# Moving the expert counting of chunks 0 and 1 to earlier places in the instruction streams

## The edit

On VectorE, in the stage in which chunk 3 is encoded and chunk 2 softmaxed (w == 1), the routing of chunk 0 moves ahead of chunk 3's norms, its `places` move from behind chunk 2's softmax maximum to ahead of the square of the pattern, and its shares follow. On TensorE the counting matmuls of chunk 0 take the place of the encode between the two pattern halves, and the encode follows the second half; the banks for the counting change with it. In the next stage `places(1)` goes between the second and third amplitude step of chunk 2. The shares of chunks 1 and 3 come behind the rows.

```diff
--- before.py
+++ after.py
@@ -745,10 +745,10 @@
             return transpose_x, first_step, second_step, step, other_steps
 
         def places_bank(m):
-            return 7 if m == 0 else 5
+            return 5
 
         def counts_bank(m):
-            return 0 if m == 0 else 4
+            return 3 if m == 0 else 4
 
         def logits_bank(r):
             return 5 if r == NCHUNK - 2 else 1
@@ -1410,16 +1410,18 @@
                 project(f)
                 if f + 1 < NCHUNK:
                     moments(f + 1, st, mv, rt, var1)
-                norms(f)
-                encode(f)
                 if w == 1:
                     groups()
                     groups_chosen()
                     experts_picked(0)
-                    shares_of(0)
+                norms(f)
+                encode(f)
                 if w is not None:
                     amplitudes(w, 2)
                     amplitudes(w, 3)
+                if w == 1:
+                    places(0)
+                    shares_of(0)
                 if f + 1 < NCHUNK:
                     one_over_deviation(f + 1, rt, std, rstd, std1)
                     sign_values(f)
@@ -1429,8 +1431,6 @@
                 entangle(f, 0, "k")
                 pattern_less_max(b)
                 controls(f, 1)
-                if w == 1:
-                    places(0)
                 entangle(f, 1)
                 if w == 1:
                     controls(f, 2)
@@ -1485,10 +1485,12 @@
             groups()
             groups_chosen()
             experts_picked(NCHUNK - 3)
-            shares_of(NCHUNK - 3)
-            for k in range(4):
-                amplitudes(NCHUNK - 2, k)
+            amplitudes(NCHUNK - 2, 0)
+            amplitudes(NCHUNK - 2, 1)
             places(1)
+            amplitudes(NCHUNK - 2, 2)
+            amplitudes(NCHUNK - 2, 3)
+            shares_of(1)
             owners(0)
             pattern_square(NCHUNK - 1)
             pattern_max(NCHUNK - 1)
@@ -1520,11 +1522,11 @@
             groups_chosen()
             hidden(2, 0)
             experts_picked(NCHUNK - 1)
-            shares_of(NCHUNK - 1)
             hidden(3, 1)
             slots(3)
             hidden(4, 0)
             rows_of_slots(3)
+            shares_of(3)
             hidden(5, 1)
             owners(1)
             tile_columns(1)
@@ -1764,6 +1766,8 @@
                             .then_inc(z_ps[w], 2)
                         continue
                     pe.wait_ge(state_ready[w], f * 6 + 2 * k)
+                    if f == NCHUNK - 1 and k == 1:
+                        pe.wait_ge(place_ready, 1)
                     t.matmul(bank[bk][:, :], maps[:, k, 0, :], sx[:, :], start=True, stop=False)
                     t.matmul(bank[bk][:, :], maps[:, k, 2, :], sy[:, :], start=False, stop=True)\
                         .then_inc(z_ps[w], 1)
@@ -1808,8 +1812,6 @@
                 pe.wait_ge(ex_ready, b * 4 + 4)
                 if has_before(b):
                     pe.wait_ge(mix_ready, b)
-                if b == 2:
-                    pe.wait_ge(place_ready, 1)
                 for g in range(4):
                     for a in range(2):
                         ins = t.matmul(bank[7][32 * g:32 * g + 32, 0:P], pair_sum[:, 16 - 16 * a:48 - 16 * a],
@@ -1877,7 +1879,6 @@
                 bk = bank[places_bank(m)]
                 if m == 0:
                     pe.wait_ge(tri_ready, 1)
-                    pe.wait_ge(mix_ready, 2)
                 elif m == 1:
                     pe.wait_ge(state_ready["k"], NCHUNK * 6)
                 else:
@@ -1919,9 +1920,11 @@
                 if b is not None:
                     pattern(b, 0)
                 if w is not None:
-                    encode(f)
+                    places(0) if w == 1 else encode(f)
                 if b is not None:
                     pattern(b, 1)
+                if w == 1:
+                    encode(f)
                 entangle(f, 0)
                 if b is not None:
                     pattern_max(b)
```

## The program it belongs to

```python
x = x + attention(layernorm(x))            # 2 x 1024 tokens, 128 wide
def route(x):                              # per token
    scores = sigmoid(x @ gate_w.T)
    choice = scores + gate_bias
    groups = top4(sum(top2(choice in 8 groups)))
    topk = top8(where(group chosen, choice, 0))
    share = scores[topk] / sum(scores[topk]) * 2.5
h = layernorm(x)
x = x + sum_over_topk(share * expert(h)) + shared_mlp(h)
```

## The kernel as it stood

| what | before |
|---|---|
| time, median of 3 | 513.22 us |
| the profiled execution's own time | 511.43 us |
| its span | 509.5 us |
| PE busy | 424.7 us (83%) |
| VectorE (DVE) busy | 351.1 us (69%) |
| GpSimd (POOL) busy | 294.0 us (58%) |
| ScalarE (ACT) busy | 272.1 us (53%) |

### One profiled run, no edit

The page is one execution under the profiler, slowest core; times in us unless marked ns, Lnnn a source line. Parts: engine busy times, 40 slices in busy tenths (PEclk is TensorE's granted clock), DMA queues, the critical chain, the costliest instruction groups (busy, mean ns, idle before and its releaser), DMA issues.

```text
span 509.5 us, 12164 instructions
## 1 busy us (share of the span) xinstructions
PE 424.7 (83%) x3688; PEld 347.4 (68%) x3689; DVE 351.1 (69%) x1003; ACT 272.1 (53%) x500; POOL 294.0 (58%) x361
## 2 busy tenths in 40 slices
PE   5494899899979995847527889999999999999980
PEld 2242854693669454837226779999999999999550
DVE  6887446495859998952962945988766666667772
ACT  5882547466665664033205557788656666665110
POOL 8830212023020077777777777777777777777775
PEclk9599579858995899656756999999999999999995
DMA  8239939858896129679865457777776777764333
GB/s 199 52 141 211 249 108 315 156 86 301 290 224 153 42 84 248 125 172 307 269 174 177 147 158 232 236 234 221 228 237 223 226 231 230 226 216 134 115 88 88
DMA packets 107996, 96.20 MB, mean 189 GB/s; under 512 B 34482, under 2 KB 82866, under 8 KB 107954
## 3 DMA queue, kind: packets, MB, share of 16 engines
q1 hardware_dynamic: 94290, 61.95, 46.5%
q0 software_dynamic: 12800, 33.57, 20.0%
q10 hardware_dynamic: 864, 0.14, 0.2%
HBM read 44.25 MB, written 51.38 MB: 188 GB/s over the span
## 4 chain that ended last, share of the span: by engine, by line
PE 60%; DVE 15%; DMA 12%; ACT 5%; issue 4%; SPq 3%; POOL 1%; DVEq 0%
PE bank L658 15%; PE bank L678 11%; PE bank L1783 7%; PE bank L639 5%; PE bank L669 5%; DMA kbd<-k_strips 4%; PE bank L1763 3%; DMA yin<-y_rows 2%; DMA y_rows<-mix 2%; DMA q_strips<-wall 2%; PE bank L1841 2%; DMA vbd<-slot_rows,rows 1%; DVE wall L1114 1%; PE bank L1851 1%; PE bank L1861 1%
## 5 line engine op out<-in xcount | busy, mean ns | idle before, releaser
L106 POOL DMA_INDIRECT slot_rows<-xn,rows x128 | 125.8, 983 | 65.8 <-issue 38.1
L431 POOL DMA_INDIRECT vbd<-slot_rows,rows x128 | 123.1, 962 | 39.0 <-issue 30.2
L658 PE MATMUL bank<-wall,amp 128*128 x512 | 89.7, 319 | 4.5 <-DVE sh_hid L524 2.3
L658 PEld LDWEIGHTS bank<-wall,amp 128*128 128x128 f32 x512 | 78.6, 194 | 6.0 <-issue 6.0
L932 POOL DMA_DIRECT2D slot_rows<-pos_rw x32 | 17.4, 579 | 90.5 <-ACT wall L1560 56.7
L678 PE MATMUL bank<-wall,amp 88*128 x512 | 67.7, 275 | 0.5 <-DVE qs L530 0.5
L524 DVE TENSOR_TENSOR sh_hid<-ex,bank 128x176 f32<-128x176 f32 x128 | 42.4, 336 | 35.7 <-ACT ex L450 28.9
L678 PEld LDWEIGHTS bank<-wall,amp 88*128 88x128 f32 x512 | 62.3, 192 | 1.2 <-issue 1.2
L441 ACT ACTIVATE amp<-bank 128x512 f32<-128x512 f32 x64 | 38.1, 596 | 32.7 <-PE bank L639 31.9
L1783 PEld LDWEIGHTS bank<-qs,kbd 128*32 128x32 f32 x1024 | 46.3, 204 | 9.8 <-DMA kbd<-k_strips 8.1
L1783 PE MATMUL bank<-qs,kbd 128*32 128x16 f32 x1024 | 46.8, 247 | 7.0 <-DMA kbd<-k_strips 7.0
(11 more groups left out here) (270 smaller groups left out, 693.5 us busy)
## 6 DMA issues: line engine op xcount, KB each, us to landing
slot_rows<-pos_rw POOLq DMA_DIRECT2D x32, 512.0 KB, 5.5
kbd<-slot_rows SPq DMA_DIRECT2D x64, 256.0 KB
slot_rows<-qs SPq DMA_DIRECT2D x64, 256.0 KB
wall<-in_wpack SPq DMA_DIRECT2D x22, 256.0 KB
q_strips<-wall SPq DMA_DIRECT2D x16, 256.0 KB
qs<-q_strips SPq DMA_DIRECT2D x16, 256.0 KB, 5.5
k_strips<-wall SPq DMA_DIRECT2D x8, 256.0 KB
kbd<-k_strips SPq DMA_DIRECT2D x16, 128.0 KB, 6.5
```

The lines of the kernel that those rows point to most:

```text
L106: g.indirect_dma_start(out=slots_d[m // 2][:, :], out_offset=at_k, in_=xn2[:, i, :], in_offset=None)\
L431: nc.gpsimd.indirect_dma_start(out=back[:, m % BACK, :], out_offset=None, in_=slots_d[q // 2][:, :], in_offset=at_k).then_inc(here, 16)
L658: ins = t.matmul(bank[bk + n // 2][:, n % 2 * 2 * NI:(n % 2 + 1) * 2 * NI], slot_xT[:, r4 % 2, n * P:(n + 1) * P], up_cols[:, :, bass.ds(a ...
```

## Expected

GpSimd's scatters and gathers were taken to bound the end; chunk 2's rows, some 4.3 us later less 1.9 us of slack, would end it 2.4 us later. Forecast 515.5 us, 8 in 10 between 511.0 and 518.5.

## Measured

The kernel needs nearly the same time, 0.43% more.

The changed kernel takes 514.86 us (median of 20 runs, 511.58 to 517.53), the kernel before 512.56 us in the same comparison (20 runs, 510.96 to 514.88). The ratio is 1.0043, with a 95% interval of 1.003 to 1.0056: 2.2 us slower. The profiled execution of the changed kernel has a span of 513.1 us, against 509.5 us.

The account below looks back on a forecast made before the run.

Parts of the forecast that it names:

- GpSimd end 2.4 us later: At GpSimd's end: chunk 2's rows some 4.3 us later, less 1.9 us of slack, delay its end by 2.4 us.
- GpSimd's chain bounds the time: GpSimd's 128 scatters and 128 gathers, 1.27 us each and 326 us in all from 178.82, reach 505, close to the span.
- VectorE's sum over the squares of chunk 2's pattern would slip: On VectorE: counting, and ScalarE's copies and gains, ahead of the sum push it from 168.47 to about 172.5, 4 us late.
- taking the counting out behind it would return 1.7 us: Behind the pattern sum: removing the counting there returns only some 1.7 us, leaving net about 2.3 us later.
- the split of the amplitude steps would add 2 us at the circuit sum: Chunk 1's counting between chunk 2's amplitude steps delays the circuit sum by about 2 us more.
- the forecast of 4.3 us: Chunk 2's rows come some 4.3 us later, from about 2.3 us net and about 2 us at the circuit sum.
- chunk 2's rows had 1.9 us of slack: Before chunk 2's scatters: rows land at 258.4, scatters come at about 260.3, so 1.9 us caps the gain.
- The strongest way to the other side: Delays stay hidden under the pattern matmuls and GpSimd cashes 1.9 us: 511.3 us; faster by over 0.2% was given 0.23.

## Afterwards

### Why the prediction was right in size, and where its steps were off

The time came out as forecast: 2.2 us slower (ratio 1.0043, 1.003 to 1.0056), where 2.3 us over the 513.22 us of before was predicted. The main cause of the measured outcome, that starting GpSimd 7.9 us earlier made nothing faster, is the one that was named: GpSimd scatters and gathers without slack, and the rows of later chunks, above all chunk 2's, come too late for it, so that the earlier start is lost again. In the profiles chunk 2's rows are ready at 263.13 instead of 258.37 and GpSimd stands idle for 6.85 us in front of them, and for 3.71 us in front of chunk 1's; its scatters of chunk 2 begin at 263.88 instead of 262.31, although those of chunk 0 began 7.9 us earlier. With GpSimd alone held up by 4.4 us of memsets ahead of chunk 2, the kernel before took 0.79% more (0.5 to 1.09), 4.1 us. The changed kernel with the shares of chunk 3 put back, in which the rows stay late and the last gather is quick again, was still 0.41% and 0.25% slower in two comparisons (1.0003 to 1.0079 and 0.9998 to 1.0053).

That the loss came to just the 2.2 us of the forecast is in good part luck. The two profiled executions differ by 1.3 us before the change acts, so the delays are also counted from the first VectorE operation of the stage that encodes chunk 3 (146.50 before, 147.83 after). Counted so, chunk 2's scatters began only 0.24 us late and the last gather 0.85 us late, where the sum had GpSimd end 2.4 us later, and 1.4 us more came from a slow last gather that no step had. Step by step:

- That GpSimd's chain bounds the time: right as far as the last gather's start. After its first scatter the kernel before has no gap over 0.5 us on GpSimd up to the last gather at 504.59, and 4.4 us of memsets put there delayed that gather by 4.3 us. How long the last gather takes is not in the chain.
- That VectorE's sum over the squares of chunk 2's pattern would slip from 168.47 to about 172.5, 4 us, by counting on VectorE and gains on ScalarE ahead of it: right in kind. It started at 172.89; VectorE was done with the shares at 172.85 and ScalarE with the squares at 172.62, so either alone would have held it up. Counted from the stage's start the slip is 3.1 us.
- That taking the counting out behind it would return 1.7 us, net 2.3 us later: mis-sized. Counted from the stage's start TensorE's pattern of chunk 3 began 2.6 us later than before (209.03 against 205.15), so 0.5 us was returned. In two more kernels with the same order up to there it began 3.9 us later (chunk 3's shares put back) and 4.7 us later (the amplitude split taken out), and nothing was returned.
- That the split of the amplitude steps would add 2 us at the circuit sum (TensorE's sum over chunk 2's amplitudes, on which its output and routing hang): not shown as an addition. In the changed kernel the sum ended 6.2 us later and the pattern began 3.9 us later, a difference of 2.3. But with the split taken out of the changed kernel the sum was as late, 4.8 us from the stage's start against 4.9 with it, and chunk 2's rows 3.9 us late against 3.4. With the split and the moved shares in the kernel before, without the changed stage, the sum was 3.7 us and the rows 4.1 us late, and that kernel took 0.34% more, where nothing was expected of it. So either part by itself made chunk 2's rows about 4 us late, and the two together no more: the forecast of 4.3 us as a sum of both was near the measured lateness by luck. Why they do not add up stays open.
- That chunk 2's rows had 1.9 us of slack: mis-sized. It was worked out from a pace of 1.27 us for each scatter; the 65th scatter of the kernel before in fact starts at 262.31 and the rows are ready at 258.37, which is 3.9 us. Where GpSimd waits for rows of chunk 2, 0.75 us pass from the rows to the scatter (263.13 to 263.88), so 3.2 us of that could be used. The rows came 4.8 us late, 3.4 by the stage's start, and GpSimd lost 1.6 us at chunk 2's first scatter, 0.24 by the stage's start.
- Missing: TensorE's end. With the shares of chunk 3 behind its rows, one of the first expert groups is held up: TensorE waits 2.42 us, its granted clock falls (0.83 in the mean between 300 and 320 us, 1.00 before), and its last product ends at 503.89 instead of 494.95. The last gather then took 4.05 us from its start to its add, against 2.63, 1.4 us that no step of the prediction had. With the products of one expert group done six times, which made TensorE's end 7.1 us late without a late row, the last gather was slow too (3.89 us), and the kernel took 0.15% more (0.9995 to 1.0036). With chunk 3's shares moved alone TensorE's end was 5.2 us late, the last gather quick, and the kernel lost nothing measurable (0.9992, 0.9962 to 1.0021).

How the 2.2 us divide between the late rows and the slow end stays open. By the times, the kernel with late rows and a quick last gather measured 0.25 to 0.41%, the one with TensorE late and no late row 0.15%, with intervals that overlap; by the one pair of profiles, the slow last gather is the larger part, 1.4 us against 0.85. No run had late rows and TensorE's end as before. Why the last gather is slow is not shown either. Stores of the output and a pile of adds stand beside it, but no run took those away, and in the changed kernel without the amplitude split 14 adds stood beside it too, behind a TensorE as late, and it took 2.88 us.

The strongest way to the other side, that the delays would stay hidden under the pattern's matmuls and GpSimd would cash its slack, did not come about: the pattern of chunk 3 itself began 3.9 us later, 2.6 counted from the stage's start.

### What to carry to other kernels

When one engine works through a fixed list of jobs in order, the earliest job's start is worth only as much as the smallest slack of all later ones; write down for each job when its input is ready and when the engine would reach it, read the latter from the job's own line and not from a mean pace, and move the input with the least slack first. An engine whose busy share is 57% can be that engine. And when work is moved off the path, look at what stands behind its new place: after 1.9 us of shares had been put behind chunk 3's rows, TensorE, which waits for what follows them, lost some 4 us over the next groups, though putting them back in the changed kernel returned only 1.4 us of its end. Delays worked out one by one need not add up: two changes that each made the same rows about 4 us late made them 3.4 us late together.

### What the runs showed of the hardware that was not expected

A short wait can cost TensorE more than its length, and need not: a 2.42 us wait ahead of an expert group was followed by the same eight products in 2.55 us instead of 1.46, at a granted clock that averaged 0.83 of full speed over 300 to 320 us. Ahead of the group before it, a wait of 1.88 us in the kernel before left the clock at 1.00 and the products at 1.46 us; at the same place a wait of 1.84 us in the changed kernel with chunk 3's shares put back was followed by products of 2.27 us, at a clock of 0.66 in the mean between 298 and 303 us. And the same last gather of 64 KB took from its start to its add 2.63 us in the kernel before and 4.05 us in the changed one, where it ran beside 14 late adds; its own busy time went from 0.95 to 2.32 us, and was 2.32 and 2.06 us in both kernels in which only a repeated product made TensorE late. It is not so each time: with the amplitude split taken out of the changed kernel, 14 adds ran beside it and it was busy for 1.01 us.
